# Second layer: a PSUM bank of its own for each half's output group, queries and keys in the gate banks, the second pair behind an output group

### Which function is being tuned?

```python
x = L0_attn_hidden_states                      # (4, 1024, 128) float32
xn = _layernorm(x)
x = x + _L0_attn_ref(xn, ...) + _L0_ffn_ref(xn, ...)
xn = _layernorm(x)
x = x + _L1_attn_ref(xn, ...) + _L1_ffn_ref(xn, ...)

def _L1_attn_ref(x, Wq, bq, Wk, bk, Wv, bv, Wo, bo, beta):    # 64 heads of 2 channels
    q = heads(x @ Wq.T + bq)
    k = heads(x @ Wk.T + bk)
    v = heads(x @ Wv.T + bv)
    be = jnp.exp(beta)
    q = jax.nn.softmax(be * q, axis=-1)
    k = jax.nn.softmax(be * k, axis=-1)
    kv = jnp.cumsum(jnp.einsum('zsD,zsd->zsDd', k, v), axis=1)
    kn = jnp.cumsum(k, axis=1)
    num = jnp.einsum('zsD,zsDd->zsd', q, kv)
    den = jnp.sum(q * kn, axis=-1, keepdims=True)
    out = num / den
    ...
    return out @ Wo.T + bo

def _L1_ffn_ref(x, w_gate, w_up, w_down):      # hidden size 384
    ...
    h = jax.nn.silu(gate) * up
    return jnp.einsum('bsh,dh->bsd', h, wd)
```

### What does the change do?

Each half's output group has a bank: 7 for the first, 0 for the second (`Y_BANKS`); the last half group uses the bank of the ones. `project` therefore waits for the add before the last one, not for the last. Queries and keys of both halves use the gate banks 4 and 5; the second pair waits until the first pair's sigmoids have read them, and stands behind `project(b - 1, 1)` in TensorE's order; the gates wait until the second pair's sigmoids have read. On VectorE each `add_y1` stands behind the products and running sums that it stood ahead of.

```diff
--- before.py
+++ after.py
@@ -313,9 +313,9 @@
         def is_first(b):
             return isinstance(b, int) and b == 0
 
-        def y_bank(part):
-
-            return ONES_BANK if part == slice(0, TPC // 2) else Y_BANK
+        def y_bank(tc, part):
+
+            return ONES_BANK if part == slice(TPC // 2, TPC) else Y_BANKS[tc]
 
         def is_last(b):
             return isinstance(b, int) and b == B - 1
@@ -1123,7 +1123,7 @@
                     at = bt * b + TPC * tc
                     dve.wait_ge(y_done[1], 2 * b + tc + 1 + part.start // 2)
                     nc.vector.tensor_tensor(result[:, tc, part, :], xres[:, at + part.start:at + part.stop, :],
-                                            ps[:, y_bank(part), :].rearrange("p (n d) -> p n d", d=D)[:, part, :],
+                                            ps[:, y_bank(tc, part), :].rearrange("p (n d) -> p n d", d=D)[:, part, :],
                                             ALU.add).then_inc(x_added[1], 1)
 
             for n in range(2):
@@ -1144,16 +1144,16 @@
             dve.wait_ge(ones_ready, 1)
 
             def mix(b):
-                if not is_first(b):
-                    add_y1(0, b - 1)
                 products(b, 0)
                 running_sums(b, 0)
                 if is_first(b):
                     invert_sums(PAIRS - 1)
                 else:
-                    add_y1(1, b - 1)
+                    add_y1(0, b - 1)
                 products(b, 1)
                 running_sums(b, 1)
+                if not is_first(b):
+                    add_y1(1, b - 1)
                 invert(b, 0)
                 divide(b, 0)
                 if b + 2 < B:
@@ -1408,17 +1408,15 @@
             def query(b, tc):
                 if tc == 0:
                     pe.wait_ge(xnT1_ready, 2 * b + 2)
-                    wait(pe, sig_ready, 8 * b)
-                else:
-                    wait(pe, gu_taken[1], 4 * BLK * b)
-                nc.tensor.matmul(ps[:, QK_BANKS[2 * tc], :], wT[:, W_Q1, :], xnT1(b, tc), start=True, stop=True
-                                 ).then_inc(qk1_done, 1)
-
-            def key(b, tc):
-                if tc == 0:
                     wait(pe, gu_taken[1], 4 * BLK * b)
                 else:
                     pe.wait_ge(sig_ready, 8 * b + 2)
+                nc.tensor.matmul(ps[:, QK_BANKS[2 * tc], :], wT[:, W_Q1, :], xnT1(b, tc), start=True, stop=True
+                                 ).then_inc(qk1_done, 1)
+
+            def key(b, tc):
+                if tc == 1:
+                    pe.wait_ge(sig_ready, 8 * b + 4)
                 nc.tensor.matmul(ps[:, QK_BANKS[2 * tc + 1], :], wT[:, W_K1, :], xnT1(b, tc), start=True, stop=True
                                  ).then_inc(qk1_done, 1)
 
@@ -1447,11 +1445,11 @@
                     pe.wait_ge(ctx_taken, UNITS)
                 for part in parts(b, tc):
                     tiles = range(part.start, part.stop)
-                    bank = y_bank(part)
+                    bank = y_bank(tc, part)
                     if bank == ONES_BANK:
                         pe.wait_ge(scans, 3 * (c + 1))
                     else:
-                        wait(pe, x_added[1], c)
+                        wait(pe, x_added[1], c - 1)
                     for n in tiles:
                         for k in range(BLK):
                             nc.tensor.matmul(ps[:, bank, n * D:(n + 1) * D], hid1[:, tc, k, n * P:(n + 1) * P],
@@ -1472,15 +1470,15 @@
                 query(b, 0)
                 value(b, 0)
                 key(b, 0)
-                query(b, 1)
-                key(b, 1)
                 if is_first(b):
                     for n in range(2):
                         turn_xn1(1, n)
                 else:
                     project(b - 1, 1)
+                query(b, 1)
+                key(b, 1)
                 value(b, 1)
-                pe.wait_ge(sig_ready, 8 * b + 6)
+                pe.wait_ge(sig_ready, 8 * b + 8)
                 gates_and_ups(b, 0, range(2))
                 if is_first(b):
                     pe.wait_ge(xnT1_ready, 4)
@@ -1518,8 +1516,8 @@
 ROOT_STEPS = 1 + 3 * NEWTON
 LN_STEPS = 2 * TPC + 1 + ROOT_STEPS + 1
 GU_BANKS = (3, 2)
-DEN_BANK, ONES_BANK, Y_BANK = 1, 6, 7
-QK_BANKS = (0, 4, 5, 0)
+DEN_BANK, ONES_BANK, Y_BANKS = 1, 6, (7, 0)
+QK_BANKS = (4, 5, 4, 5)
 
 _INS = ['L0_attn_hidden_states', 'weights', 'int_weights', 'vectors', 'output_biases']
```

More of the change, by code:

```diff
@@ L1410, in query @@
                     pe.wait_ge(xnT1_ready, 2 * b + 2)
-                    wait(pe, sig_ready, 8 * b)
+                    wait(pe, gu_taken[1], 4 * BLK * b)
                 else:
-                    wait(pe, gu_taken[1], 4 * BLK * b)
+                    pe.wait_ge(sig_ready, 8 * b + 2)
                 nc.tensor.matmul(ps[:, QK_BANKS[2 * tc], :], wT[:, W_Q1, :], xnT1(b, tc), start=True, stop=True
@@ L1417, in key @@
             def key(b, tc):
-                if tc == 0:
-                    wait(pe, gu_taken[1], 4 * BLK * b)
-                else:
-                    pe.wait_ge(sig_ready, 8 * b + 2)
+                if tc == 1:
+                    pe.wait_ge(sig_ready, 8 * b + 4)
                 nc.tensor.matmul(ps[:, QK_BANKS[2 * tc + 1], :], wT[:, W_K1, :], xnT1(b, tc), start=True, stop=True
```

### Where does the old version spend its time?

One profiled execution on the slowest core, in us unless ns is written; L12 is line 12 of the kernel. 1 busy time (PEld: TensorE's weight loads), 2 busy tenths in 40 slices (PEclk: granted clock), 3 DMA queues, 4 the chain that ended last, 5 costly groups with the idle time before them and its releaser, 6 DMA issues.

```text
span 845.7 us, 17851 instructions
## 1 busy us (share of the span) xinstructions
PE 808.8 (96%) x7076; PEld 279.8 (33%) x7076; DVE 749.9 (89%) x913; ACT 687.4 (81%) x1258; POOL 187.6 (22%) x197
## 2 busy tenths in 40 slices
PE   8968999999999999999999999999999999989998
PEld 6523543222222222222222222222222233346665
DVE  7948788999999999999999999999999964798976
ACT  4733349999999999999999999999999988855762
POOL 3624662000110010001001000100010011387666
PEclk9989999999999999999999999999999999999999
DMA  4164120123041222304122330403132020111000
GB/s 140 49 137 102 54 60 26 25 50 69 15 102 29 51 51 63 65 19 96 33 52 51 63 66 16 97 13 74 42 73 45 9 79 26 42 47 41 25 26 26
DMA packets 38028, 45.43 MB, mean 54 GB/s; under 512 B 14580, under 2 KB 27124, under 8 KB 36408
## 3 DMA queue, kind: packets, MB, share of 16 engines
q1 hardware_dynamic: 37080, 42.51, 21.9%
q10 hardware_dynamic: 864, 1.77, 0.6%
HBM read 26.15 MB, written 13.63 MB: 47 GB/s over the span
## 4 chain that ended last, share of the span: by engine, by line
PE 67%; DVE 20%; SPq 4%; ACT 3%; POOL 2%; issue 2%; DMA 1%; POOLq 0%; DVEq 0%; ACTq 0%
PE ps L1357 28%; PE ps L1343 25%; DVE negmax L993 12%; PE ps L1186 5%; PE ps L1320 3%; PE ps L1198 2%; ACT probs L859 2%; PE ps L1457 2%; SPq L418 1%; DVE probs L939 1%; POOL arena L345 1%; DMA q_far<-arena 1%; POOL arena L648 1%; DVE arena L1109 1%; PE ps L1287 1%
## 5 line engine op out<-in xcount | busy, mean ns | idle before, releaser
L993 DVE TENSOR_REDUCE negmax<-ps 128x1 f32<-128x1024 f32 x512 | 587.3, 1214 | 45.1 <-PE ps L1320 44.9
L859 ACT ACTIVATE probs<-ps 128x512 f32<-128x512 f32 x1024 | 549.5, 595 | 35.0 <-PE ps L1343 12.7
L1357 PE MATMUL ps<-probs,v_st 128*32 128x256 f32 x4096 | 327.0, 391 | 10.5 <-ACT probs L859 10.4
L1343 PE MATMUL ps<-qb,kb 50*128 50x512 bf16 x1024 | 310.8, 381 | 0.2
L1320 PE MATMUL ps<-ka,qa 48*128 48x512 bf16 x980 | 300.5, 382 | 7.1 <-DMA ka<-k_far 4.9
L1357 PEld LDWEIGHTS ps<-probs,v_st 128*32 128x32 f32 x4096 | 80.7, 108 | 225.4 <-ACT probs L859 214.2
L1343 PEld LDWEIGHTS ps<-qb,kb 50*128 50x128 bf16 x1024 | 63.3, 93 | 211.7 <-ACT probs L859 193.2
L356 POOL CAST nm_parts<-nm_turned 128x32 bf16<-128x32 f32 x30 | 6.9, 229 | 480.9 <-DVE nm_turned L1002 480.9
L1186 PE MATMUL ps<-xnT,wT 128*128 128x512 f32 x192 | 93.8, 612 | 3.8 <-ACT arena L751 3.3
L648 POOL TENSOR_TENSOR arena<-arena 128x512 f32<-128x512 f32 x48 | 63.9, 1340 | 51.5 <-ACT arena L753 51.5
L1320 PEld LDWEIGHTS ps<-ka,qa 48*128 48x128 bf16 x980 | 57.7, 93 | 35.2 <-issue 17.1
(11 more groups left out here) (110 smaller groups left out, 438.3 us busy)
## 6 DMA issues: line engine op xcount, KB each, us to landing
qa<-q_near SPq DMA_DIRECT2D x16, 256.0 KB, 4.2
qb<-q_near SPq DMA_DIRECT2D x16, 256.0 KB, 4.4
v_st<-arena SPq DMA_DIRECT2D x16, 256.0 KB, 4.0
qb<-nm_parts SPq DMA_DIRECT2D x256, 1.0 KB, 1.7
c_scr<-ctx_raw SPq DMA_DIRECT2D x16, 256.0 KB, 2.0
xres<-_attn_hidden_states_dram SPq DMA_DIRECT2D x8, 256.0 KB, 7.3
q_near<-arena SPq DMA_DIRECT2D x32, 64.0 KB
q_far<-arena SPq DMA_DIRECT2D x32, 64.0 KB
```

The lines of the kernel that those rows point to most:

```text
L859: nc.scalar.activation(probs[:, g % 2, k, :], ps[:, b_bank(g, k), :], ACT.Exp).then_inc(exp_done, 1)
L993: nc.vector.tensor_reduce(negmax[:, par, h // (HPG // 2), h % (HPG // 2), tt:tt + 1], ps[:, slot:slot + 2, :], AX.XY, ALU.max, negate=True ...
L1343: nc.tensor.matmul(ps[:, b_bank(g, k), :], kb[rows, par, kt * P:(kt + 1) * P], qb[rows, par, 4 * slot + k, :], start=True, stop=True).then ...
L1357: last = nc.tensor.matmul(ps[32 * q:32 * q + 32, 7, cols], v_st[:, par, kt, slot, :], probs[:, g % 2, q, cols], start=(u_g == 0 and half = ...
```

### What were the times without the change?

| | |
|---|---|
| median of 3 runs | 844.78 us (844.49 to 846.83) |
| the profiled execution's own time | 847.51 us |
| its span | 845.7 us |
| TensorE (PE) busy | 808.8 us, 96% |
| VectorE (DVE) busy | 749.9 us, 89% |
| ScalarE (ACT) busy | 687.4 us, 81% |
| GpSimd (POOL) busy | 187.6 us, 22% |

### What was expected?

The prediction took TensorE's stream of groups to set the pace in the second layer. Its terms, -0.4 (second batch) + 2.9 (third) + 2.2 (clock), fourth batch 0, sum to +4.7 us: 849.5 us, range 846.3 to 851.6.

### Did it help?

New time over old: 1.0067, so slower.

| | before | after |
|---|---|---|
| median | 845.91 us (844.49 to 848.27, 7 runs) | 851.72 us (849.46 to 855.95, 7 runs) |
| ratio | | 1.0067, 95% interval 1.0047 to 1.0088 |
| span of the profiled execution | 845.7 us | 854.1 us |
| TensorE busy | 808.8 us | 813.5 us |
| ScalarE busy | 687.4 us | 687.4 us |

The kernel became slower by 5.8 us. The profiled execution of after is the slowest of its seven (855.95 us), and 1.92 us of its longer span lie in the first layer, which the change doesn't touch: its second layer starts at 728.72 us, that of before at 726.80. So the second layer is compared by stretches, each from one batch's first query to the next batch's, the last one to the end of the last add.

A forecast was written before the change was run, and what follows sets the result against it.

The forecast's parts named there:

- The waits for the add and the half clock behind the longer one go away: Second layer, second and third batch, TensorE: own banks remove waits and half clock, 2.86 + 1.5 + 0.93 = 5.3 us.
- Second batch: ScalarE's slack of 2.85 us takes up its delay: Second layer: first silu at about 769.0 instead of 768.56, third gate group at 769.6 instead of 770.0, -0.4 us.
- Third batch: ScalarE has no slack: Second layer: first silu at 800.8 instead of 797.4, third gate group at 801.4 instead of 798.47, +2.9 us.
- New idle time makes the clock fall: TensorE idles about 3.5 us ahead of the third gate group in both middle batches; half clock costs 2.2 us together.
- Fourth batch: the silu is late: Second layer: silu late by 1.7 us, but GpSimd sets the end, its gate products beginning at 825.8 anyway, 0 us.

### Why was the prediction right?

The main cause: the second half's query and key stand behind the output group on TensorE, so that ScalarE's four sigmoids of the second half, and behind them its table load, its eight normalisations and its first silu, start 3 us later than before, and TensorE waits 2.2 us for that silu in the second and third batch. With the query and key alone put back ahead of the output group the kernel took 844.83 us, where the kernel before took 847.41 us (the ratio, estimated apart from the medians, is 0.9982, with an interval of 0.9968 to 0.9996), and its second layer was 8.9 us shorter than the changed kernel's in the profiled executions. With that order alone put into the kernel before it took 864.05 us (ratio 1.0217). With the eight normalisations made over one column each instead of 128, the chain on ScalarE got 0.85 us shorter, and so did each of the two batches.

The time was forecast at 849.5 us, slower, within 846.3 to 851.6. It came to 851.72 us, against 845.91 us before. The forecast started from 844.78 us, the median of three runs; on that base the ratio of 1.0067 gives 850.4 us, within the range, while the median of the seven runs lies 0.1 us above it. The rise of 5.8 us stands against 4.7 us forecast. The forecast added up four terms, one for each of the last three batches and one for the clock. Point by point, by the trace of one execution of each kernel:

- *The waits for the add and the half clock behind the longer one go away.* They did. The output group of the batch before follows the first key at once in both batches and takes 2.84 us, where it had waited 2.86 and 0.93 us and had once taken 4.33 us.
- *Second batch: ScalarE's slack of 2.85 us takes up its delay, -0.4 us.* Right. The third gate group, the first that needs a bank freed by this batch's first silu, comes 15.13 us into the batch instead of 15.80. Without half clock the batch takes 31.23 us, before 31.79 us: -0.6 us.
- *Third batch: ScalarE has no slack, +2.9 us.* Right. The third gate group comes 15.12 us into the batch instead of 12.47 (798.47 - 786.00), and without half clock the batch takes 29.42 us, before 26.67 us: +2.75 us.
- *New idle time makes the clock fall, 2.2 us for both batches.* Right in kind for this execution, too small in size: half clock in both, 1.60 and 1.54 us. The reason given was loose. It spoke of 3.5 us of idle time ahead of the third gate group; it was two pieces, 0.98 us (1.16 in the third batch) ahead of the first gate products and 2.23 us ahead of the third gate group, with 2.85 us of work on four gate products and the pair sums between them. And the loss isn't certain: with only VectorE's order put back, the profiled execution had the same 1.16 and 2.23 us of idle time in the third batch and kept the full clock.
- *Fourth batch: the silu is late, but GpSimd, which sets the end there, begins its gate products when it did, 0 us.* This step missed; the batch takes 1.1 us more. GpSimd's first gate product does start on time, 13.1 us into the batch in both kernels. The second one doesn't. Timeline before, where the batch begins at 812.67:

```profile
825.77 2.50 POOL L648 TENSOR_TENSOR arena<-arena 128x512 f32<-128x512 f32 x2
825.89 0.59 ACT L753 COPY arena<-ps 128x512 f32<-128x512 f32 x1 [0.20 <-PE ps L1186]
```

and after, where it begins at 819.91:

```profile
833.02 1.27 POOL L648 TENSOR_TENSOR arena<-arena 128x512 f32<-128x512 f32 x1
834.56 0.59 ACT L753 COPY arena<-ps 128x512 f32<-128x512 f32 x1 [0.20 <-PE ps L1186]
835.23 1.26 POOL L648 TENSOR_TENSOR arena<-arena 128x512 f32<-128x512 f32 x1 [0.93 <-ACT arena L753]
```

Before, the two run back to back, as the copy of the second block was through 0.5 us before GpSimd wanted it. After, the copy comes 14.65 us into the batch instead of 13.22, 1.4 us later, and GpSimd, which sets the end, waits 0.93 us. The forecast asked for the first product only and not for the slack of the next one. The order is only part of this 1.1 us: with the query and key put back ahead of the output group GpSimd still waited 0.45 us for that copy, and the batch took 31.40 us, 0.6 us more than before. There the second half's key waits 0.8 us for the first pair's sigmoids to free the shared banks.

So -0.6 + 2.75 + 3.1 + 1.1 = 6.4 us by the trace of the slowest execution, 5.8 us by the medians. The forecast of 4.7 us had nothing for the fourth batch and 0.9 us too little for the clock. The part that was meant to help did: the new banks and waits and VectorE's order, with the query and key left where they were, make the second layer 2.4 us shorter by the profiled executions. What makes the change a loss is the order on TensorE.

On the clock the Trainium skill, "TensorE: Matmul & The Clock Gate", in the part on the HAM clock gate, says that the gate passes half of the pulses, 1.2 GHz, after idleness, that how busy the engine was recently decides, and that the point at which it switches varies from run to run, since the monitor runs free of the kernel. This case agrees: over the same products of the third batch, behind the same 1.16 and 2.23 us of idle time, the granted clock fell to 0.50 in the changed kernel's profiled execution, and with VectorE's order put back the products ran in the 3.86 us of full clock. On the table load the Trainium skill's "ScalarE: Activation LUTs", in "What ACT_TABLE_LOAD costs", gives about 1283 ns for the load; the trace has 1.28 us. The same part adds about 1380 ns of drain to each switch. The trace doesn't show it here: the load starts 0.02 us behind the last sigmoid, and the next activation starts 1.3 us after the load starts. The measurement decides: in this kernel a switch delays the normalisations by 1.4 us in all.

### What carries over to other kernels?

When a product is moved behind another group on an engine, follow what reads it on the next engine, to the first buffer that the first engine wants back; the price is that chain's delay less the slack found there, and two stages of one kernel can differ in it by nearly 3 us (here 2.85 us of slack in one batch, none in the next). Ask for the slack of the second and third item of a pipeline too, not only of the first. A new bank and a new order are two changes: by the profiled executions the new banks gained 2.4 us here (with VectorE's order), and the order on TensorE lost 8.9 us, 3.1 of them by half clock.

### What did the runs show of the hardware?

Half clock need not set in during the idle time. In the kernel before it did, near the end of the wait for the add (PEclk 0.92 over that wait, then 0.50). In the third batch of the changed kernel it set in only after TensorE had resumed, as these windows show (PEclk 0.96, then 0.50; the products resume at 804.07):

```profile
801.60:804.00 2.40, 0.24 (x1) 0.00 (x0) 2.40 (x3) 2.40 (x8) 0.68 (x1) 1.00 0.00 0
804.00:805.50 1.50, 1.43 (x3) 0.68 (x4) 1.50 (x3) 0.69 (x3) 0.87 (x1) 0.96 0.00 0
805.50:807.00 1.50, 1.50 (x3) 0.62 (x2) 1.50 (x1) 0.77 (x2) 0.40 (x1) 0.50 0.58 175
```

In the second batch it set in as the products resumed at 771.25: PEclk was 1.00 over the time from 768.00 to 771.20 and 0.52 over the next 1.5 us. Each case cost 1.5 to 1.6 us over the eight products. The kernel with its idle time filled also scattered least, 849.70 to 851.15 us in six runs, where the changed kernel had 849.46 to 855.95 us in seven.

On ScalarE a normalisation of 128 columns takes 0.40 us (3.17 us for eight), and one of a single column still 0.29 us (2.32 us for eight): by these two points about three quarters of the time doesn't depend on the columns.
